# Order of loads, cast issues and statistics in the first microseconds of a transformer layer on eight cores

**Profile.** One profiled execution on the slowest core, in us unless ns is written; L12 is line 12 of the kernel. 1 busy time (PEld: TensorE's weight loads), 2 busy tenths in 40 slices (PEclk: granted clock), 3 DMA queues, 4 the chain that ended last, 5 costly groups with the idle time before them and its releaser, 6 DMA issues.

```text
span 1838.3 us, 31579 instructions; the slowest of 8 cores (1833.1 to 1838.3 us)
## 1 busy us (share of the span) xinstructions
PE 1798.1 (98%) x10096; PEld 879.3 (48%) x10096; DVE 777.5 (42%) x1697; ACT 533.1 (29%) x1138; POOL 186.3 (10%) x354
## 2 busy tenths in 40 slices
PE   4999999999999999999999999999999999999999
PEld 2444444444445445554454454455554444444444
DVE  4443116511676345655554333566443120442331
ACT  2221002202454246543332541334352141120110
POOL 3111101100011131113000000300000200000000
PEclk9999999999999999999999999999999999999999
DMA  9999986999876843334444544443354444444643
GB/s 202 234 201 191 195 195 157 194 192 191 209 177 172 189 150 127 116 127 138 144 135 136 173 138 139 141 141 131 129 182 147 145 145 156 151 151 151 195 156 107
DMA packets 82235, 296.32 MB, mean 161 GB/s; under 512 B 9632, under 2 KB 9760, under 8 KB 82080
## 3 DMA queue, kind: packets, MB, share of 16 engines
q1 hardware_dynamic: 69552, 249.16, 41.3%
q0 software_dynamic: 12240, 44.11, 17.4%
q10 hardware_dynamic: 288, 1.05, 0.2%
HBM read 311.12 MB, written 52.43 MB: 198 GB/s over the span
## 4 chain that ended last, share of the span: by engine, by line
PE 94%; DMA 2%; DVE 1%; issue 1%; ACT 1%; POOL 0%; DVEq 0%; ACTq 0%; POOLq 0%; SPq 0%
PE d_ps L811 35%; PE d_ps L851 31%; PE d_ps L828 18%; PE a_ps L923 2%; PE d_ps L923 2%; DMA ring<-gu_b 2%; PE a_ps L451 1%; PE a_ps L305 1%; PE a_ps L498 1%; PE a_ps L412 1%; DMA x_tm<-xin 1%; PE a_ps L413 1%; PE a_ps L463 0%; PE a_ps L524 0%; ACT ftm L430 0%
## 5 line engine op out<-in xcount | busy, mean ns | idle before, releaser
L851 PE MATMUL d_ps<-ring,big 128*128 128x512 bf16 x2176 | 487.4, 379 | 0.8 <-DVE th_t L1116 0.7
L851 PEld LDWEIGHTS d_ps<-ring,big 128*128 128x128 bf16 x2176 | 207.1, 98 | 233.5 <-issue 2.3
L991 ACT ACTIVATE th_t<-d_ps 128x512 f32<-128x512 f32 x192 | 115.4, 601 | 590.6 <-PE d_ps L811 590.6
L811 PE MATMUL d_ps<-fmX,ring 128*128 128x512 bf16 x1152 | 266.4, 382 | 4.2 <-DMA ring<-gu_b 2.8
L811 PE MATMUL d_ps<-fmZ,ring 128*128 128x512 bf16 x1152 | 256.3, 379 | 0.0
L1116 DVE SCALAR_TENSOR_TENSOR th_t<-th_t,d_ps 128x512 f32<-128x512 f32 x192 | 131.8, 686 | 232.1 <-ACT th_t L991 232.0
L430 ACT ACTIVATE ftm<-a_ps,nmax 128x128 bf16<-128x128 f32 x512 | 146.9, 371 | 231.7 <-DVE nmax L420 231.7
L811 PEld LDWEIGHTS d_ps<-fmZ,ring 128*128 128x128 bf16 x1152 | 110.6, 98 | 125.6
L811 PE MATMUL d_ps<-fmY,ring 128*128 128x512 bf16 x768 | 169.2, 379 | 1.4 <-ACT fmY L314 1.4
L811 PEld LDWEIGHTS d_ps<-fmX,ring 128*128 128x128 bf16 x1152 | 109.6, 98 | 126.5 <-issue 8.6
L828 PE MATMUL d_ps<-fmX,ring 128*128 128x512 bf16 x640 | 144.9, 379 | 0.0
(11 more groups left out here) (89 smaller groups left out, 1561.0 us busy)
## 6 DMA issues: line engine op xcount, KB each, us to landing
ring<-gu_b SPq DMA_DIRECT2D x144, 512.0 KB, 3.3
ring<-w_b SPq DMA_DIRECT2D x128, 512.0 KB, 3.2
ring<-d_b SPq DMA_DIRECT2D x72, 512.0 KB, 3.2
w_b<-w_f POOLq DMA_DIRECT2D x32, 512.0 KB, 9.3
ring<-gu_i POOLq DMA_DIRECT2D x24, 512.0 KB, 16.8
gu_b<-ring SPq DMA_DIRECT2D x24, 512.0 KB, 16.4
ring<-q_b SPq DMA_DIRECT2D x16, 512.0 KB, 4.1
ring<-k_b SPq DMA_DIRECT2D x16, 512.0 KB, 6.0
```

The costliest lines, as they stand in the source:

```text
L811: r = e.matmul(d_ps[bank][:, :], ring[:, so + g * 1024 + k * 128:so + g * 1024 + (k + 1) * 128], xT[:, k * 512:(k + 1) * 512], start=(k == ...
L851: r = e.matmul(d_ps[t][:, :], lhs[:, o:o + 128], ring[:, so + i * 512:so + (i + 1) * 512], start=(s == 0 and i == 0), stop=(s == n_slots - ...
L991: e.activation(th_t[:, (n % 2) * 512:(n % 2 + 1) * 512], d_ps[2 * (n % 2)][:, :], AF.Tanh, scale=TANH_SC).then_inc(s_tanh, 1)
```

**Starting point.**

| | before |
|---|---|
| median time | 1841.48 us |
| time of the profiled execution | 1839.98 us |
| its span, slowest core | 1838.3 us |
| spans of the eight cores | 1833.1 to 1838.3 us |
| TensorE busy (matmul) | 1798.1 us, 98% |
| VectorE, ScalarE, GpSimd busy | 777.5, 533.1, 186.3 us |
| DMA moved by the profiled core | 296.32 MB, mean 161 GB/s |

**Task.**

```python
x = x + 0.5 * ffn(layernorm(x), w_gate, w_up, w_down)
x = x + attn(layernorm(x), Wq, Wk, Wv, Wo, omega, W1, b1, W2, b2, gamma, beta)
x = x + 0.5 * ffn(layernorm(x), w_gate, w_up, w_down)

def ffn(x, w_gate, w_up, w_down):          # weights int32, times 1/127
    gate = einsum('bsd,hd->bsh', x, wg)
    up = einsum('bsd,hd->bsh', x, wu)
    return einsum('bsh,dh->bsd', silu(gate) * up, wd)
```

**Modification.** On GpSimd, the cast of slot 0 now waits for x0; the rstd of x0 and x1 stand before the cast of slot 1, and those of x2 and x3 between it and the casts of slots 2 to 7. GpSimd's waits for x2 and x3 by their DMA semaphores go. The rstd of block 1 stay behind the casts and the load of omega. On SyncE, the loads of x4 to x7 wait for slot 0 to have landed, instead of x2; and the first store of a copy waits until slot 4 has landed, with the stores behind it.

```diff
--- before.py
+++ after.py
@@ -655,7 +655,7 @@
             e.dma_start(b1c[:, :], b1c_in).then_inc(s_const, 16)
             e.dma_start(gbc[:, :], gbc_in).then_inc(s_const, 16)
 
-            e.wait_ge(s_x[2], 16)
+            e.wait_ge(s_lc[0], 16)
             for t in range(4, 8):
                 e.dma_start(xt(t), xin[t * 128:(t + 1) * 128, :]).then_inc(s_x[t], 16)
             for n in range(SL_GU2):
@@ -664,6 +664,9 @@
                         e.dma_start(xt(t), xin[t * 128:(t + 1) * 128, :]).then_inc(s_x[t], 16)
                 if n == 12:
                     e.dma_start(b2r[:, :], b2r_in).then_inc(s_b2r, 16)
+                if n == 0:
+
+                    e.wait_ge(s_lc[4], 16)
                 e.wait_ge(s_lc[n % RING], 16 * (n // RING + 1))
                 e.dma_start(gu_b[n] if n < SL_D1 else d_b[n - SL_D1],
                             slot(n)).then_inc(s_st[n % RING], 16)
@@ -728,18 +731,20 @@
 
         def pool_program(e):
             e.memset(phalf[:, :], -0.5).then_inc(s_half, 1)
+
+            e.wait_ge(s_x[0], 16)
             e.dma_start(slot(0), slots[0][0], max_dma_last_dim=8192).then_inc(s_lc[0], 16)
-
-            e.wait_ge(s_x[2], 16)
+            e.wait_ge(s_half, 1)
+            pool_ln_rstd(e, LN1, 0, 0)
+            pool_ln_rstd(e, LN1, 0, 1)
             e.dma_start(slot(1), slots[1][0], max_dma_last_dim=8192).then_inc(s_lc[1], 16)
-            e.wait_ge(s_x[3], 16)
+            pool_ln_rstd(e, LN1, 0, 2)
+            pool_ln_rstd(e, LN1, 0, 3)
             for n in range(2, RING):
                 e.dma_start(slot(n), slots[n][0], max_dma_last_dim=8192).then_inc(s_lc[n], 16)
             e.dma_start(omT[:, :], omD_in).then_inc(s_om, 16)
-            e.wait_ge(s_half, 1)
-            for b in range(2):
-                for j in range(4):
-                    pool_ln_rstd(e, LN1, b, j)
+            for j in range(4):
+                pool_ln_rstd(e, LN1, 1, j)
             for n in range(RING, SL_GU2):
                 if n in (12, 13, 15, 16):
                     pool_ln_rstd(e, LN1, 2, (12, 13, 15, 16).index(n))
```

**Effect.** Change in run time: -0.21%.

The changed kernel takes 1835.42 us against 1839.74 us before (medians); the ratio is 0.9979, 95% interval 0.9972 to 0.9986, or 3.9 us less. In the profiled execution it took 1834.95 us with a span of 1833.5 us, now on core 0.

What follows compares the result with a forecast made beforehand. The prediction took the casting DMAs in full queues to limit the first pass: 9 us won at the first matmul, about 5.5 given back as ring waits, 3.5 kept, so 1841.5 - 3.5 = 1838 us, range 1831.5 to 1842.5.

Steps and rivals of the forecast that it cites:

- The sum: Whole kernel: 9 us won at the first matmul, about 5.5 given back, 3.5 kept; 1841.5 - 3.5 = 1838 us.
- The first matmul was to start at 20 to 21 us: Head of the kernel: first matmul some 9 us earlier, from 29.57 us, as x2 and x3 land sooner and normalising starts sooner.
- 2.4 us of slack: End of the first pass: slot 23 landed at about 179.2 us, TensorE needs it at 181.6 us.
- TensorE would catch the casts: First pass: a TensorE starting 9 us earlier catches the casts and waits; the bytes ahead of slot 23 remain the same.
- the rival: First pass: casts go faster when issued earlier, the whole 9 us stay, 1832 us; no chance of its own given.
- Some 5.5 us were to be given back: First pass, before 180 us: TensorE waits for the ring and loses about 5.5 of the 9 us won.
- the limit that the prediction named: First pass: the casts are the limiting stream, about 7.1 us a slot against 6.9 us that TensorE takes.
- Everything behind the first pass was only to shift: Rest of the kernel: runs at TensorE's own pace and only shifts, with no further gain or loss.
- the step before: First pass: about 5.5 us given back as waits for the ring before 180 us, 3.5 us kept.
- Holding back the first stores: Head of the kernel: holding stores changes only their order; the bytes ahead of slot 23 remain the same.

**Why the prediction was right in its sum and wrong in its terms.**

The prediction was 1838 us, 3.5 us less; 1835.42 us against 1839.74, 4.3 us less by the medians and 3.9 by the ratio, was measured. (The sum started from 1841.48 us, the median known then.) That the sum came out is luck: of the gain at the start the slowest core kept about 1.3 us where 3.5 were forecast, and behind the first pass over the weights (the first 200 us) it won about 2.6 us where nothing was.

The main cause of the measured 3.9 us is that the slowest core no longer waits for its weights near 462 us, far behind the code that was changed. There the loads of stored weight copies met four weight casts that GpSimd issues at about 435 us. With only these four casts moved away, the kernel before loses that wait and gains 2.6 us (ratio 0.9986); in the changed kernel the same move brings nothing (0.9979 with and without it). What is left for the first pass is the difference, 1.3 us: the slowest core gives most of its 9 us back there, near 108 us, while it waits for a store that lands late. The intervals of the two ratios overlap, so the split may be another; in the two profiled executions it is 2.9 us for the wait and 1.9 for the first pass.

Point by point:

- The first matmul was to start at 20 to 21 us, some 9 us earlier: right. It moved from 29.57 to 20.05 us on the slowest cores of the two profiles; the chain leaves the loads of x at 7.4 instead of 14.7 us, and the rstd no longer stand behind seven cast issues.
- The last of the gate and up weights, which GpSimd casts in pieces of 512 KB into a ring of eight slots, was not to land before 179 us, with 2.4 us of slack, so TensorE would catch the casts: this step failed as it stands. It took the landing times of each core for a fixed supply. A cast is issued when TensorE frees its slot and the store of that slot has landed, and on core 3 the landings came forward with TensorE: the stores of the last twelve gate and up slots now begin at 89.92 us instead of 100.67 and the last is issued by 171.9 instead of 179.7, at a DMA share of 1.0 before and after. Two of the eight cores (1 and 3) wait for no cast and keep all 9 us, as the rival had it that the casts go faster when issued earlier. What was nearly fixed is the sum of two neighbours: by 172 us cores 2 and 3 had moved 72.5 MB before and 72.7 after, but core 3 35.7 and then 37.3, core 2 36.7 and then 35.4.
- Some 5.5 us were to be given back as waits for the weight ring before 180 us: the direction was right, the place and the size were not. The slowest core gives back nearly all that it won, most of it near 108 us. There GpSimd waits for the store of piece 7 (its copy to HBM) before it may cast piece 15 into the same slot, 15.5 us on core 4; a store there takes 51.9 us from issue to landing where the slowest took 35.3 before. The last statistics (rstd) of the third block of rows stand behind that cast on GpSimd, TensorE idles 4.5 us, and the next pair of matmul groups takes 5.6 instead of 3.6 us at half clock. With the rstd put ahead of that wait TensorE waited for the late pieces instead (up to 6.2 us on a core, ratio 0.9984). With 2 MB of x loads moved behind the store, this wait went and the ratio was 0.9962 (1833.23 us). It was the completion of a store in a full queue that bound, not the landing of the last cast. Only then does the limit that the prediction named appear: waits of 1.8 to 3.2 us, nearly all at 170 to 180 us, on five of eight cores.
- Everything behind the first pass was only to shift: this failed, and it hid the error in the step before. The rest of the program took 1636.2 us on the slowest core before and 1631.6 after, because of the wait near 462 us. The row for it was in the page of the kernel before and was not taken into the sum:

```profile
L811 PE MATMUL d_ps<-fmX,ring 128*128 128x512 bf16 x1152 | 266.4, 382 | 4.2 <-DMA ring<-gu_b 2.8
```

- Holding back the first stores of the copies until a later piece has landed was to change only their order: right for the time. Without this hold the change has the same ratio, 0.9979; the hold alone has 1.0004. It does move the waits: the one near 108 us is on five cores with the hold and on two without it.

The Trainium skill, "DMA: Bandwidth & Descriptors", section "Issuing engines are not separate DMA queues", says that transfers started by SyncE, ScalarE and GpSimd run on the same 16 DMA engines and interleave. The trace agrees: with GpSimd's four casts moved, SyncE's loads on core 3 landed in 3.8 instead of 21.3 us (medians, 425 to 475 us). The Trainium skill, "TensorE: Matmul & The Clock Gate", section "HAM oscillation — how this bites in real kernels", says that a long wait for data drops the clock, so that the next matmuls start at the lower rate. The trace agrees: after 4.5 us of waiting the granted clock was 0.53 and 16 matmuls took 5.63 instead of 3.62 us.

Open: why the changed kernel has no wait near 462 us, though it issues the same four casts at the same place. It is not that all its cores come earlier: core 2 ends the first pass at 201.5 us, as before (201.9), and its wait of 2.1 us is gone. The rows point to the neighbours. In the six kernels measured with the four casts in place (24 pairs of neighbours: 0 and 1, 2 and 3, and so on), each of the 6 pairs that ended the first pass within 0.9 us of each other has the wait, and none of the 18 that were 1.2 us or more apart; after the change all are 2.6 us or more apart. So the four casts seem to cost time only where two neighbours meet them together, and the change would have won its 2.6 us by driving neighbours apart; no run set that distance on purpose. Why the changed kernel drives them apart, and which of two neighbours gets more, is open as well.

**What to carry to other kernels.**

A gain at the start of a program whose DMA queues are full counts only as far as the slowest core keeps it: follow each core to a common point (here the end of the first pass) and look at the remainder separately, and set neighbouring cores side by side: here one of two mostly kept the gain and the other lost it. An in-order queue that waits for a store's completion holds back everything behind it, small statistics included; ask of each wait in it which transfer ends it, and what stands ahead of that transfer. A sum that comes out right can hold two wrong terms; a second, unrelated wait on the slowest core is as good a candidate as the place that was changed.

**What was not expected of the hardware.**

In the changed kernel the slowest 512 KB store of the first pass took 50.6 to 55.6 us from issue to landing on every core, beside medians of 11 to 15 us, at a DMA share that was no higher than before; before the change the slowest took 30.0 to 39.2 us. And eight cores that run the same program on the same amount of data ended the first pass up to 9 us apart, with neighbours on opposite sides: in 19 executions the spans of two neighbours had a correlation of -0.54 to -0.81, those of cores of different pairs one of about 0 on average.
